# Output projection in pieces among the edge-count blocks, in a graph transformer layer on one core

## The diff under test

The twenty pieces of the output projection are put in front of the first twenty edge-count blocks, and their preparation and their sums are put between blocks on ScalarE and VectorE. The parts of Wo move to the place of XTh and XTl, which are stored to DRAM at the start of attention and read back in chunks during aggregation. Groups have seven tiles instead of four. The limits are loaded two blocks ahead, the offset without a run-time bounds check and not at all on TensorE. In attention the constant that comes from the sum of the values is computed from VT, brought to its place by a small matmul and added as a bias while ctxT is copied; it was a matmul of its own at the end of each context sum. The transposes of VT come ahead of the first query products. The messages of the aggregation are computed on ScalarE, those of one chunk among the count blocks (before: on GpSimd, two chunks).

```diff
-    GT = 4
+    GT = 7
+    SC = (GT + 1) // 2
...
         def turns_of(eng, tiles=True):
-            begin, turn = 0, turn_load(eng, 0)
+            begin, turns = 0, [turn_load(eng, b, tiles) for b in range(2)]
             for b in range(NB):
-                end, offset = turn
-                if b + 1 < NB:
-                    turn = turn_load(eng, b + 1)
+                end, offset = turns[b]
+                if b + 2 < NB:
+                    turns.append(turn_load(eng, b + 2, tiles))
...
+        def turn_offset(eng, b):
+            return nc.values_load(limi[0:1, 2 * NB + b:2 * NB + b + 1], engines=[eng.engine], min_val=-b * EG * GT, max_val=ET,
+                                  skip_runtime_bounds_check_because=EXACT)
...
+            # ScalarE, at the start of attention
+            for i, xt in enumerate((XTh, XTl)):
+                act.dma_start(xt_d[i], xt[:].bitcast(F32)).then_inc(s_xs, 16)
...
+            # SyncE, in aggregation
+            def load_xt(c):
+                for i, xt in enumerate((XTh, XTl)):
+                    sp.dma_start(xt[:, c].bitcast(F32), xt_d[i, :, c]).then_inc(s_xr[c % 2], 16)
...
+            # VectorE, head pair
+                dve.wait_ge(s_vt, 3 * j + 3)
+                nc.vector.reduce_sum(vs[:], VT[:], X_AXIS).then_inc(s_vs, 1)
                 keys(0)
                 keys(1)
                 keys(2)
+                dve.wait_ge(s_vsp, j + 1)
+                nc.vector.tensor_scalar(cbias[0:DH + 1, :], bank(0)[0:DH + 1, 64:66], epsrow[0:DH + 1, :], None, ALU.add).then_inc(s_cb, 1)
...
-                chain(nc.vector.reduce_sum(vsum[0:P, :, 0:DH], PA[0:P, 0:1280].rearrange("p (b a d) -> p a d b", b=BLK, a=2), X_AXIS))
-                nc.vector.tensor_scalar(vsum[0:P, :, 0:DH], vsum[0:P, :, 0:DH], RATIO * EPS, None, ALU.mult).then_inc(s_v, 1)
...
+            # ScalarE, aggregation
+            def messages(c):
+                m = msg[c if c < 2 else 2 - c % 2]
+                act.wait_ge(s_ml[c % 2], 16 * (c // 2 + 1))
+                for b in range(BLK):
+                    ins = nc.scalar.activation(m[0:P, b], m[0:P, b], ACT.Relu, bias=shift[0:P, b:b + 1], scale=rstd[0:P, b:b + 1])
+                ins.then_inc(s_ms, 1)
...
             # VectorE, after the loop over the tiles of count block b (ScalarE: attention_parts alone)
+                if b % 2 == 0:
+                    attention_parts(b // 2 + 1)
+                elif b < 2 * BLK:
+                    residual(b // 2)
...
             # TensorE, head pair
+                pe.wait_ge(s_vs, j + 1)
+                for a in range(2):
+                    ins = nc.tensor.matmul(bank(0)[0:DH + 1, 64 + a:65 + a], pick[:, a, :], vs[:], start=True, stop=True)
+                ins.then_inc(s_vsp, 1)
...
-                pe.wait_ge(s_ke, PAIRS * j + 5)
-                pe.wait_ge(s_ql, 3 * j + 1)
-                dash_queries(0)
                 pe.wait_ge(s_qdc, 2 * j + 1)
                 pe.wait_ge(s_stc, j + 1)
                 for b in range(BLK):
                     ins = nc.tensor.transpose(PA[0:P, 128 * b:128 * b + 128], VT[:, P * b:P * b + P], ident[:])
                 ins.then_inc(s_vtp, 1)
+                pe.wait_ge(s_ke, PAIRS * j + 5)
+                pe.wait_ge(s_ql, 3 * j + 1)
+                dash_queries(0)
...
             # TensorE, output projection and counts
-            with pe.Fori(1, BLK // 2) as i:
-                for u in range(2):
-                    project_attention(i * 2 + u, u, 0)
-            pe.wait_ge(s_wol, 2)
-            with pe.Fori(BLK // 2, BLK) as i:
-                for u in range(2):
-                    project_attention(i * 2 + u, u, 1)
-            pe.wait_ge(s_ro, 2 * BLK)
-            pe.wait_ge(s_prd, STAB_D)
...
-            for b, begin, end, offset in turns_of(nc.tensor):
+            for b, begin, end, offset in turns_of(nc.tensor, tiles=False):
+                if b < 2 * BLK:
+                    project_attention(b // 2, b % 2)
```

More of the change, by code:

```diff
@@ L216, in build @@
         ohl = r_w("ohl", [128, GT, 128], BF16)
[L217 to L233, removed]
+        dist = r_w("dist", [128, SC, 128], BF16)
+        r_x = Region(O_X, O_T)
+        woh = [r_x(f"woh{h}", [128, K, HALF], F32R) for h in range(2)]
+        wol = [r_x(f"wol{h}", [128, K, HALF], F32R) for h in range(2)]
+        atth = r_x("atth", [128, 2, K, P], F32R)
+        attl = r_x("attl", [128, 2, K, P], F32R)
+        b2row = r_x("b2row", [128, 2, HALF], F32)
+        ROWS = ((0, 2), (2, PAIRS))
+        rows = [r_x("rows0", [128, 2, 2, HALF], F32), at("rows1", [128, PAIRS - 2, 2, HALF], F32, O_C + 50016)]
+        woraw = at("woraw", [128, 2, K, HALF], F32, O_V)
+        CHUNK = [128, BLK, 128]
+        r_v = Region(O_V, O_C)
+        parts = [[r_v(f"{n}0", CHUNK, F32R) for n in ("Eh", "El", "Mh", "Ml")], [r_v("Eh1", CHUNK, F32R)]]
+        Ef = [at("Ef0", CHUNK, F32, O_V + 20480), at("Ef1", CHUNK, F32, O_T)]
+        msg = [at("msg0", CHUNK, F32, O_V + 25600), at("msg1", CHUNK, F32, O_T + 5120), at("msg2", CHUNK, F32, O_T + 10240)]
+        r_t = Region(O_T + 15360, O_V)
+        parts[1] += [r_t(f"{n}1", CHUNK, F32R) for n in ("El", "Mh", "Ml")]
         r_w = Region(O_W, ARENA)
@@ L359, in build @@
         s_v = sem("s_v")
+        s_vs = sem("s_vs")
+        s_vsp = sem("s_vsp")
+        s_cb = sem("s_cb")
+        s_pick = sem("s_pick")
         s_cx = sem("s_cx")
@@ L382, in build @@
         s_cs = sem("s_cs")
-        s_wor = sem("s_wor")
+        s_wor = sems("s_wor", 2)
+        s_xs = sem("s_xs")
+        s_xr = sems("s_xr", 2)
         s_woh = sem("s_woh")
@@ L450, in build, with turn_end, turn_load, turns_of @@
         s_fin = sem("s_fin")
[L452 to L456, removed]
-            begin, turn = 0, turn_load(eng, 0)
+        EXACT = "the limits are sums of group counts, each between one and EG, computed just before"
+        def turn_end(eng, b):
+            return eng.value_load(limi[0:1, NB + b:NB + b + 1], min_val=b + 1, max_val=(b + 1) * EG)
+        def turn_offset(eng, b):
+            return nc.values_load(limi[0:1, 2 * NB + b:2 * NB + b + 1], engines=[eng.engine], min_val=-b * EG * GT, max_val=ET,
+                                  skip_runtime_bounds_check_because=EXACT)
+        def turn_load(eng, b, tiles):
+            return (turn_end(eng, b), turn_offset(eng, b) if tiles else None)
+        def turns_of(eng, tiles=True):
+            begin, turns = 0, [turn_load(eng, b, tiles) for b in range(2)]
             for b in range(NB):
-                end, offset = turn
-                if b + 1 < NB:
-                    turn = turn_load(eng, b + 1)
+                end, offset = turns[b]
+                if b + 2 < NB:
+                    turns.append(turn_load(eng, b + 2, tiles))
                 yield b, begin, end, offset
@@ L500, in _ @@
             sp.wait_ge(s_qps, 3 * HP)
-            sp.dma_start(woraw[:], cols_by_k(Wo)[:, :, 0:HALF]).then_inc(s_wor, 16)
-            sp.wait_ge(s_wol, 1)
-            sp.dma_start(woraw[:], cols_by_k(Wo)[:, :, HALF:D]).then_inc(s_wor, 16)
+            sp.wait_ge(s_xs, 32)
+            for h in range(2):
+                sp.dma_start(woraw[:, h], cols_by_k(Wo)[:, :, HALF * h:HALF * h + HALF]).then_inc(s_wor[h], 16)
             sp.wait_ge(s_as, HP * PAIRS)
-            sp.dma_start(b2row[0:P, :], b2.rearrange("(a n) -> a n", a=1).to_broadcast([P, D])).then_inc(s_b2, 16)
@@ L507, in load_residual @@
[L507 to L510, removed]
-            for g in range(2):
[L513 to L527, removed]
+            def load_rows(g, turn):
+                r0, r1 = ROWS[g]
+                if turn == 1:
+                    sp.wait_ge(s_rs[g], 16 * (r1 - r0))
+                sp.dma_start(rows[g][0:P].rearrange("p r h d -> p r (h d)"), x_b[:, PAIRS * turn + r0:PAIRS * turn + r1]).then_inc(s_rl[g], 16)
@@ new lines, in _, with load_messages @@
+            load_rows(0, 0)
+            sp.dma_start(b2row[0:P].rearrange("p h d -> p (h d)"), b2.rearrange("(a n) -> a n", a=1).to_broadcast([P, D])).then_inc(s_b2, 16)
+            load_rows(1, 0)
+            def load_messages(c):
+                sp.dma_start(msg[c if c < 2 else 2 - c % 2][0:P], x_b[:, :, 128 * c:128 * c + 128]).then_inc(s_ml[c % 2], 16)
+            for b in range(BLK):
+                g = 0 if b % PAIRS < 2 else 1
+                if b == 4:
+                    load_rows(0, 1)
+                    sp.wait_ge(s_wol, 2)
+                    load_messages(0)
+                if b == 6:
+                    load_rows(1, 1)
+                sp.wait_ge(s_ro, b + 1)
+                sp.dma_start(res_b[:, b], rows[g][0:P, b % PAIRS - ROWS[g][0]].rearrange("p h d -> p (h d)")).then_inc(s_rs[g], 16)
@@ new lines, in load_xt, with load_w1 @@
+            def load_xt(c):
+                for i, xt in enumerate((XTh, XTl)):
+                    sp.dma_start(xt[:, c].bitcast(F32), xt_d[i, :, c]).then_inc(s_xr[c % 2], 16)
+            def load_w1(m):
```

(175 more changed lines are left out.)

75 lines of the change are left out of this document (41 added, 34 removed).

## The program it belongs to

```python
xn = layernorm(x)                                   # x: 1250 x 768
# graph part: 41250 edges (src, dst), sorted by dst
msg = relu(xn[src]) + 1e-7
alpha = segment_softmax(msg * t, dst)
g = segment_sum(msg * alpha, dst) + xn
g = relu(batchnorm(g @ W1 + b1)) @ W2 + b2
# attention part: 12 heads of 64, random features (proj: 256 x 64)
qp, kp = feature_map(xn @ Wq), feature_map(xn @ Wk)  # 256**-0.5 * (exp(..) + 1e-4)
ctx = einsum('bhsm,bhsd->bhmd', kp, xn @ Wv)
a = einsum('bhsm,bhmd,bhs->bhsd', qp, ctx, 1 / (qp . sum kp)) @ Wo
x = x + (xn + g) + a
x = x + experts(layernorm(x))                       # top 1 of 8 experts
```

## Baseline

| | before |
|---|---|
| median of three runs | 1468.87 us |
| the profiled execution's own time | 1474.43 us |
| its span | 1472.2 us |
| TensorE busy | 1238.8 us (84%) |
| VectorE busy | 799.3 us (54%) |
| ScalarE busy | 539.3 us (37%) |
| GpSimd busy | 249.9 us (17%) |
| mean granted TensorE clock | 0.927 |

### One profiled run, no edit

How to read it: one execution, slowest core, us unless ns; L and a number is a source line. 1 busy time by engine, 2 the same in 40 slices (tenths; PEclk the granted TensorE clock), 3 DMA queues, 4 the chain that set the end, 5 groups by cost and what they waited for, 6 DMA issues and landing times.

```text
span 1472.2 us, 21561 instructions
## 1 busy us (share of the span) xinstructions
PE 1238.8 (84%) x6938; PEld 991.0 (67%) x6938; DVE 799.3 (54%) x1442; ACT 539.3 (37%) x1096; POOL 249.9 (17%) x153
## 2 busy tenths in 40 slices
PE   2599999999999899676778999799989995677870
PEld 2487878787878688122224888688889995566750
DVE  5834343535353656778885776401143553777752
ACT  1242424242424322587775121113132321454530
POOL 0010101001010100401120362000000000566543
PEclk9699999999999999798879999999999996799995
DMA  5101010101000123200000000012120212888845
GB/s 150 33 1 33 0 32 0 32 0 33 0 0 10 63 96 110 62 0 18 1 18 0 18 18 0 22 54 86 43 85 0 88 49 89 288 279 290 282 151 162
DMA packets 88074, 99.29 MB, mean 67 GB/s; under 512 B 5376, under 2 KB 79566, under 8 KB 88031
## 3 DMA queue, kind: packets, MB, share of 16 engines
q1 hardware_dynamic: 81815, 86.61, 18.3%
q0 software_dynamic: 2960, 8.62, 1.9%
q10 hardware_dynamic: 3256, 3.51, 0.7%
HBM read 83.85 MB, written 14.86 MB: 67 GB/s over the span
## 4 chain that ended last, share of the span: by engine, by line
PE 70%; DVE 11%; issue 6%; ACT 6%; DMA 4%; SPq 1%; DVEq 1%; ACTq 1%; POOL 1%; POOLq 0%
PE PS L1495 14%; PE PS L1720 9%; PE PS L1758 8%; PE PS L1738 8%; PE PS L1706 6%; PE PS L1819 4%; PE PS L1574 4%; PE PS L1522 3%; DVE w12l L1395 3%; PE PS L1675 3%; PE PS L1541 2%; PE PS L1564 2%; DMA rtile<-in_x_dram 2%; ACT w12h L918 2%; PE PS L1836 1%
## 5 line engine op out<-in xcount | busy, mean ns | idle before, releaser
L1706 PE MATMUL PS<-ohk,ohl 128*128 128x500 bf16 x400 | 137.2, 451 | 30.6 <-DVE ohk L1313 16.4
L1313 DVE TENSOR_SCALAR ohk<-plus,ekey 128x500 bf16<-128x500 f16 x400 | 137.4, 372 | 37.6 <-PE PS L1706 25.7
L1706 PEld LDWEIGHTS PS<-ohk,ohl 128*128 128x128 bf16 x400 | 40.5, 101 | 124.9 <-DVE ohk L1313 113.3
L1495 PE MATMUL PS<-XTh,wh 128*128 128x512 f32 (+1 forms) x324 | 121.5, 375 | 3.3 <-DVE wl L1083 3.3
L1495 PE MATMUL PS<-XTl,wh 128*128 128x512 f32 (+1 forms) x324 | 119.8, 370 | 0.0
L1495 PE MATMUL PS<-XTh,wl 128*128 128x512 f32 (+1 forms) x324 | 119.4, 369 | 0.0
L667 POOL DMA_INDIRECT xg<-xn_scratch,tok x17 | 44.4, 2612 | 372.2 <-DVE tok L1144 349.7
L1395 DVE TENSOR_TENSOR w12l<-w12raw,w12h 128x3072 fp32r<-128x3072 f32 x17 | 88.9, 5227 | 20.1 <-ACT w12h L918 20.1
L1758 PE MATMUL PS<-w2h,hth 128*125 128x384 f32 x240 | 82.8, 345 | 4.8 <-DVE htl L1353 4.8
L856 ACT ACTIVATE ohl<-dist,ones 128x128 bf16<-128x128 bf16 x200 | 73.8, 392 | 27.6 <-PE PS L1706 26.7
L1758 PE MATMUL PS<-w2l,hth 128*125 128x384 f32 x240 | 81.8, 341 | 0.0
(11 more groups left out here) (310 smaller groups left out, 2927.7 us busy)
## 6 DMA issues: line engine op xcount, KB each, us to landing
w12raw<-in_L_ffn_w_dram SPq DMA_DIRECT2D x34, 768.0 KB, 7.7
w3raw<-in_L_ffn_w_dram SPq DMA_DIRECT2D x17, 768.0 KB, 9.2
w1raw<-in_L_gnn_W_dram SPq DMA_DIRECT2D x12, 384.0 KB, 3.7
w2raw<-in_L_gnn_W_dram SPq DMA_DIRECT2D x8, 576.0 KB, 4.8
rtile<-in_x_dram SPq DMA_DIRECT2D x4, 937.5 KB
res_scratch<-rtile SPq DMA_DIRECT2D x20, 187.5 KB
msg<-in_x_dram SPq DMA_DIRECT2D x6, 625.0 KB
xn_scratch<-xn SPq DMA_DIRECT2D x10, 375.0 KB
```

Of the source, the lines that this page charges most:

```text
L1313: nc.vector.tensor_scalar(ohk[:, u, :], plus[:, 0:BLK * DB], ekey[:, bass.ds(tile + u, 1)], float(-BLK * DB * b), ALU.subtract, ALU.is_equ ...
L1495: ins = nc.tensor.matmul(where[:, 0:c1 - c0], w[:, n, k, :], xt[:, k, c0:c1], start=(k == 0 and w is wh and xt is XTh), stop=(k == K - 1 a ...
L1706: nc.tensor.matmul(counts, ohl[:, u, :], ohk[:, u, :], start=False, stop=False, skip_group_check=True).then_inc(s_ohf, 1)
```

## On the chip

Change in run time: -7.4%.

The changed kernel takes 1362.16 us (median of four runs, 1360.67 to 1364.1) against 1470.88 us for the kernel before in the same comparison: a ratio of 0.9261, 95% interval 0.9237 to 0.9286, about 109 us faster. The prediction was 1400 us with a range of 1365 to 1430.

What follows compares the result with a forecast made beforehand. TensorE, busy 197 us, was taken to bound the merged projection and counts; TensorE's waits for VectorE bounded the head pairs. 1468.9 - 21 (attention) - 48 (merged stage) gave about 1400 us, range 1365 to 1430.

Steps and rivals of the forecast that it cites:

- The stretch takes about 236 us: End of attention to first aggregation: projection and edge counts merged take about 236 us, 48 less than 284.
- TensorE's 197 us: Merged projection and counts: TensorE busy 197 us, from 69 us of projection and 128 us of counts.
- the factor of 1.2: Merged stage: ratio of stage length to busiest engine's time, the old ratio lowered a little for longer loops.
- VectorE's 179 us: Merged stage: VectorE busy 179 us, from 145 us of counts and about 34 us for attl and residual sums.
- Seven buffers let the other engines run ahead during a piece: Merged stage: seven buffers let VectorE and ScalarE run ahead during a projection piece; no separate size given.
- 350 tiles if few blocks need a third group: Edge counts: groups of seven make 14 tiles a block, 350 instead of 400, shrinking engine times by an eighth.
- 3.5 us back in each of six pairs: Attention head pairs: moving the value sum earlier, onto transposed values, gives about 3.5 us a pair, 21 us.
- The 2.05 us after the value sum: Attention head pairs: issue following the value sum's 1.41 us before query maxima start, while TensorE waits for VectorE.
- Storing and reloading the input hides: Input stores and reloads should hide behind long work; the 138.75 us of aggregation should stay dense.
- Slower if the pieces overlap with nothing: Merged stage 310 us for 284 and head pairs giving nothing: about 1495 us; chance of slower 0.03.

## Looking back

### Why the prediction was right on the side and short on the size

Of the 109 us, 98 lie in the stretch from the end of attention to the first aggregation, which fell from 284.8 to 186.7 us. Its main cause is shown: the output projection now runs on TensorE while VectorE and ScalarE build one-hot tiles for the edge counts, and with seven tiles built ahead TensorE is dense in those blocks. With the projection put ahead of the counts again the kernel took 1407.39 us, 42 us more in the comparison of ratios; with four tiles built ahead instead of seven 38 us more; with the loop limits loaded as before 12 us more. These three are each taken from the changed kernel and do not add up to its gain: either half of the first cause undone costs some 40 us. The rest of the stretch's gain is that the counts got shorter even behind the projection, 151 us in that order against 207 before; no run divides that fall among its causes.

- **"The stretch takes about 236 us":** wrong, 186.7 us, and this is the step that put the time outside the range. The mis-sized term is TensorE's 197 us, made of 69 us of projection and 128 us of counts; TensorE was busy 160 us. The projection was right (3.4 us a piece, 70.7 us in all). The counts came to about 90 us. They were priced at seven eighths, for the fewer tiles, of the 146 us for which TensorE showed as busy in the old stage, 137 of them in count matmuls, and that busy time overstated the work in two ways. TensorE was fed too late: at the full clock its matmuls came mostly two or three at a time, at 0.31 us of busy time each on average, and once tiles wait for it they follow each other at 0.212 us. And 121 of the 400 matmuls started at the low clock (1.2 GHz), at 0.43 us each; at 0.31 us each they would have made some 14 us less (an estimate from these figures). So of the 37 us by which the term was too long, some 12 us (seven eighths of 14) are the clock, by this estimate, and most of the rest is the feeding. With the factor of 1.2 that was put on the busiest engine the 37 us became 44; the factor itself was nearly right (184.4/159.9 = 1.15). VectorE's 179 us was too high as well, at 153.75 measured: in the old stage GpSimd's work on the messages stretched seven one-hot operations to 19.5 us together, and the prediction counted that as VectorE's work. The Trainium skill, in "Perfetto Trace Analysis" under "Identifying the Most-Contended Engine", says that matmul busy share is not a good measure of how close TensorE is to its peak. The trace agrees, though here busy time overstated the work, where the page has pipelined matmuls look smaller.
- **"Seven buffers let the other engines run ahead during a piece"** (one of the twenty parts of the projection): right, and shown: at the same 400 tiles, the kernel takes 1370.55 us with groups of eight tiles and 1403.42 us with groups of four. The Trainium skill's "Perfetto Trace Analysis" says, under "Optimization Strategy", that interleaving regimes with different busiest engines may help; the 42 us that the kernel loses without it agree.
- **"350 tiles if few blocks need a third group"** (the tiles of one turn of a block's loop, seven now and four before): right, no block needs one. Groups of eight, with 50 tiles more, took 5 us more, within the noise of the two intervals, and 11 us more in the traced stage.
- **The limit loads:** the prediction gave them no price of their own. They are worth 12 us: with the loads as before, TensorE waits for no other engine for 1.18 us at a change of blocks, against about 0.55 us now.
- **"3.5 us back in each of six pairs"** of attention heads, for the value sum taken out of VectorE's way: wrong, 1.25 us a pair, and the end of attention came 9.8 us earlier instead of 21. Two things were missed. The 2.05 us after the value sum was not its cost: VectorE was held until GpSimd's 5.05 us subtraction of the next weights ended, and after the change the bias is held until the same moment (3.58 us for a 0.16 us operation). Delaying that subtraction brought the bias back to 0.16 us. And the chain through VectorE ran beside 4.50 us of TensorE's context sum, so that only TensorE's idle time there, 1.61 us before and 1.75 us after, could be given back. With the subtraction delayed in both kernels the change still brings just 1.36 us a pair.
- **"Storing and reloading the input hides"** behind longer work: nothing in the trace speaks against it. The matmuls of the first aggregation take 138.76 us against 138.75 before.
- **"Slower if the pieces overlap with nothing":** did not come. Even with the projection fully ahead of the counts, the changed kernel took 1407.39 us, since its counts alone fell from 207 to 151 us.

The granted clock is not what divides four tiles from seven: with groups of four it was 0.98 over the stage, above the changed kernel's 0.97, and that kernel was 38 us slower. Between the kernels before and after it can be a part of the gain: over the stretch it was 0.87 before and 0.97 after. The longest slow stretch before, 13.7 us, began while TensorE sat idle for 3.17 us behind a one-hot operation that ended with one of GpSimd. No run held the clock, or moved GpSimd's messages, by itself, so what either is worth in the whole is not shown.

Left open: how the fall of the counts in sequence, 207 to 151 us, divides among the seven tiles, the loads, the work taken off GpSimd and the clock, since the first two were undone only in the interleaved order and the others not at all; and the 3.7 us behind the first aggregation.

### What to carry to other kernels

Price an engine that waits for its input by its spacing when it is fed, not by its busy time while it starves, and look at the clock it was granted then: 0.212 us in a dense run, 0.31 us in runs of two and three and 0.43 us at the low clock were the same matmul here. When a long piece of one engine's work is put among short steps that others feed, give the feeders as many buffers as they can fill during the piece; at the same work that was worth 32 us. Before counting a shortened wait on a chain as gain, look at the idle time of the engine that would use it, and at what ends at the same moment on another engine.

### What the runs showed of the hardware

A VectorE operation on SBUF operands can be held for microseconds by a GpSimd subtraction that reads two SBUF operands: 0.16 us became 3.58 us and 0.23 us became 2.28 us, ending within 0.1 us of the 5.05 us subtraction, five times a run, and both went back when it was moved. The one-hot operations of the kernel before show the same pattern (3.63 us where most take about 0.35, ending 0.14 us after a GpSimd operation of 3.46 us); no run moved that one. Reductions from PSUM beside the subtraction kept their 1.22 us. The Trainium skill states this under "Who interferes with whom" in "SBUF — State Buffer": the two engines share one pair of ports, which the first holds for its whole instruction, and a VectorE instruction with two SBUF inputs contends with a GpSimd instruction that reads SBUF. The trace agrees for the bias, which reads two.

The 128x500 bf16 matmul of the counts took 0.212 us each in a dense run at a granted clock of 1.00 (2.54 us for twelve) and 0.42 us each in one at 0.50 (5.04 us for twelve, in the kernel before).
